# Three turns between the stages of a two-layer decoder: logits moved ahead, transposes taken out, first query passes split

## The chip, the cores and the metric

One core of a Trainium2 chip runs the whole program: TensorE (PE, with its weight loads as PEld), VectorE (DVE), ScalarE (ACT), GpSimd (POOL) and SyncE (SP), which issues most transfers. The metric is the device time of one execution in microseconds, as the median of several runs.

## The reference

Sixteen sequences of 56 tokens with 256 channels go through two decoder layers of three blocks each, every block followed by a residual add and a layer norm. The context has 1500 tokens for each sequence.

```python
x = _layernorm(x + L0_attn(x))            # long convolution with gates
x = _layernorm(x + L0_xattn(x, ctx))      # linear attention over the context, relu features
x = _layernorm(x + L0_ffn(x))             # 8 experts, the best 2 of softmax(x @ wg.T)
x = _layernorm(x + L1_attn(x))            # ternary weights, tokens rounded to 8 bits
x = _layernorm(x + L1_xattn(x, ctx))      # grouped queries, 16 heads of 128, 4 of keys
x = _layernorm(x + L1_ffn(x))             # 16 experts, the best 6
```

In the query projection of L1_xattn, which the change touches, `q = x @ Wq + bq` is split into heads of 128 channels, and each head of each token is divided by the root of its mean square. Float32 products are built from bfloat16 parts: a value is its upper half (high) and the rest (low), and high x high, high x low and low x high are added.

## The kernel before

The tokens stand padded as 8 tiles of 128 rows (two sequences of 64 places each): x_rows holds them by rows, x_chan by channels. A stage writes its result to x_rows and, where the next one wants it, turns it into x_chan: transpose_pe (TensorE, L185) turns a tile by a product with the identity into PSUM, and transpose_copy (ScalarE, L193) copies two tiles at a time to x_chan.

The program is a row of stages: linear_layers (L0_attn, L0_xattn and the keys and states of all sixteen contexts), experts for L0_ffn, ternary_attention, grouped_queries, grouped_context, grouped_output, experts for L1_ffn. Within a stage each engine has its own list of instructions, in the order in which the code writes it, and semaphores tie them together. At a stage's end every engine drains; GpSimd waits for all, lets them go, clears the semaphores of the stage (L94), and one more barrier follows (L95). No instruction of the next stage starts ahead of that.

In linear_layers an order written out by hand mixes context work with the convolution and with the queries of the 8 token tiles. After the last context's state (L783) the last token tile, number 7, goes through the chain alone: attend (L784; products of its query features with the state kvbd, which VectorE has to build first), VectorE's division, attended (turns the rows), ScalarE's copy, output (product with wo), VectorE's residual and variance, GpSimd's power (L560), VectorE's norm, final (turn), ScalarE's copy to x_chan. Between these steps TensorE has the router's logits of the tokens (logits_of, L257: 8 columns for each tile, two products of 128 channels, each of them two passes in float32) for tiles 0 to 2, 3 to 6, and 7 at the end.

In experts the last VectorE step is the norm to x_rows (L161). When the stage is not the last, transposes and copies to x_chan follow (L1307 and L1308 on TensorE, L1345 and L1346 on ScalarE). The stage after it, ternary_attention, reads x_rows; x_chan is written again at its end.

In grouped_queries VectorE makes the low half of the tokens (gq_xl, L1919), and TensorE waits for both channel halves of it (split_ready, L1879). Then for each of 16 heads come two projections, one for each half of the tokens (project, L1845: six products of 448 columns, high and low weights and tokens), the sums of squares (squares, L1853, L1862), and the spreading of the scales one head later (spread, L1874). ScalarE copies each projection and squares it (L1899, L1900), GpSimd splits the squares (gq_sql, L1834) and takes the power (L1840), VectorE scales.

Of the kernel before, what the change touches and what calls it, by code (L numbers as in the profile page):

```python
# [24 lines left out]
NT = TOK // P  # L25
D = 256
KD = D // P
# [304 lines left out]
def linear_layers(env):  # L332
# [22 lines left out]
    with ExitStack() as ctx:  # L355
# [247 lines left out]
        def _(pe):  # L603
# [168 lines left out]
            for s in range(SLOTS):  # L772
# [8 lines left out]
                if s:  # L781
                    state(*divmod(s - 1, NTT))
            state(B - 1, NTT - 1)  # L783
            attend(NT - 1)  # L784
            pe.wait_ge(first_loaded, 32)
            logits_of(env, pe, 8, 0, range(0, 3))
            attended(NT - 1)
            output(NT - 1)
            logits_of(env, pe, 8, 0, range(3, NT - 1))
            final(NT - 1)  # L790
            pe.wait_ge(fin.chan_ready, NT)
            logits_of(env, pe, 8, 0, (NT - 1,))
# [295 lines left out]
def experts(env, tag, E, TOPK, renorm, names, last, tw=None):  # L1088
# [10 lines left out]
    with ExitStack() as ctx:  # L1099
# [143 lines left out]
        @block.tensor  # L1243
        def _(pe):
            def up(n):
                j, u = n // NU, n % NU
                c, h, r = u // 2, u % 2, rows(n)
                if u == 0 and j:
                    pe.wait_ge(w1_ready, j)
                if n == 1:  # L1250
                    pe.wait_ge(x_split, 1)
                if n >= 2:
                    pe.wait_ge(t1_ready, n - 1)
                for a in range(2):
                    at = 2 * P * c + a * r
                    for i, (k, (p1, p2)) in enumerate((k, ab) for k in range(KD) for ab in THREE):
                        w = w1l[j % 2][:, k, at:at + r] if p1 else upper(w1[j % 2][:, k, at:at + r])
                        m = pe.matmul(ps[0:r, bank(n, a), 0:N], w, x_part(p2, k, h), start=(i == 0), stop=(i == 5))  # L1258
                if tw and n == TW_AT:
                    pe.wait_ge(tw_abs, 4)  # L1260
                    m = pe.matmul(ps[:, bank(n, 1), N:N + 4], env.ones[:, :], tw.total[:, :], start=True, stop=True,
                                  skip_group_check=True)
                m.then_inc(up_ps, 1)

            def down(n):
                j, u = n // NU, n % NU
                c, h, r = u // 2, u % 2, rows(n)
                if u == 0:
                    pe.wait_ge(w2_ready, j + 1)
                pe.wait_ge(gl_ready, n + 1)  # L1270
                for d in range(KD):
                    at = slice(d * P, (d + 1) * P)
                    for i, (p1, p2) in enumerate(THREE):
                        w = w2l[0:r, j % 2, c, at] if p1 else upper(w2[0:r, j % 2, c, at])
                        m = pe.matmul(ps[:, 2 * h + d, 0:N], w, gl[0:r, u, :] if p2 else g_high(r, u),  # L1275
                                      start=(j == 0 and c == 0 and i == 0), stop=(j == NP2 - 1 and c == 2 and i == 2),
                                      skip_group_check=True)
                m.then_inc(down_ps, 1)

            for n in range(UNITS):  # L1280
                if n < UNITS:
                    up(n)
                if n == 1:
                    pe.wait_ge(wt_ready, 1)
                    for t in range(NT):
                        m = pe.transpose(ps[0:E, 1 + t // 4, t % 4 * P:(t % 4 + 1) * P], wt[:, t, :], env.ident[:, :])
                        if t % 4 == 3:
                            m.then_inc(wtt_ps, 1)
                if NU <= n < UNITS:
                    down(n - NU)  # L1290

            def back_to_rows(h):
                pe.wait_ge(y_chan, 2 * h + 2)
                for t in half_of(h):
                    if t >= 4:
                        pe.wait_ge(norm.y_used, t - 3)
                    for k in range(KD):
                        m = pe.transpose(ps[:, 4 + t % 4, k * P:(k + 1) * P], yp[:, k, t * P:(t + 1) * P], env.ident[:, :])
                    m.then_inc(norm.y_ready, 1)

            pe.wait_ge(t1_ready, UNITS)
            for u in (0, 2, 4, 1, 3):
                down(UNITS - NU + u)
            back_to_rows(0)
            down(UNITS - 1)
            back_to_rows(1)
            if not last:  # L1307
                transpose_pe(env, pe, norm, env.x_rows, (0, 1))  # L1308

        @block.scalar  # L1310
        def _(act):
            router.exps(act)

            def silu(n):
                r = rows(n)
                act.wait_ge(up_ps, n + 1)
                if n >= 2:
                    act.wait_ge(t1_ready, n - 1)
                act.activation(sa[0:r, n % 2, :], ps[0:r, bank(n, 0), 0:N], ACT.Silu).then_inc(sa_ready, 1)

            def high(n):
                u, r = n % NU, rows(n)
                act.wait_ge(g_ready, n + 1)
                if n >= NU:
                    act.wait_ge(down_ps, n - NU + 1)
                act.activation(gh[0:r, u, :], g[0:r, u, :], ACT.Copy).then_inc(gh_ready, 1)

            for n in range(UNITS + 4):
                if n < UNITS:
                    silu(n)  # L1330
                if n == 1:
                    for h in range(2):
                        act.wait_ge(wtt_ps, h + 1)
                        act.activation(wtt[:, h * N:(h + 1) * N].rearrange("p (b s) -> p b s", s=S),
                                       compact(ps[0:E, 1:3, :].rearrange("p a n -> p (a n)"), h),
                                       ACT.Copy).then_inc(wtt_copied, 1)
                if n >= 4 and not VIEWG:
                    high(n - 4)
            act.wait_ge(zero, 1)
            for i in range(4):  # L1340
                h, d = i // 2, i % 2
                act.wait_ge(down_ps, UNITS - 3 * (1 - h))
                act.activation(compact(yp[:, d, :], h), ps[:, i, 0:N].rearrange("p (b s) -> p b s", s=S),
                               ACT.Copy).then_inc(y_chan, 1)
            if not last:  # L1345
                transpose_copy(env, act, norm, env.x_chan, (0, 1))  # L1346

        @block.vector
        def _(v):
# [397 lines left out]
GH = 16  # L1747
# [29 lines left out]
def grouped_queries(env):  # L1777
# [8 lines left out]
    with ExitStack() as ctx:  # L1786
# [56 lines left out]
        @block.tensor  # L1843
        def _(pe):
            def project(i):  # L1845
                h, f = i // 2, i % 2
                if i >= 4:
                    pe.wait_ge(q_copied, i - 3)
                for n, (k, (a, b)) in enumerate((k, ab) for k in range(KD) for ab in THREE):
                    m = pe.matmul(ps[:, i % 4, 0:N], weights(a, k, h), tokens(b, k, f), start=(n == 0), stop=(n == 5))  # L1850
                m.then_inc(q_ps, 1)

            def squares(h):  # L1853
                if h:
                    pe.wait_ge(var_ready, h)
                pe.wait_ge(sq_low, 2 * h + 2)
                for f in range(2):
                    i = 2 * h + f
                    for t in range(4):
                        at = slice(t * QT, (t + 1) * QT)  # L1860
                        for part in range(2):
                            m = pe.matmul(ps[0:QT, 4, 4 * f + t:4 * f + t + 1],  # L1862
                                          sql[:, i % 4, at] if part else upper(sq[:, i % 4, at]), one16[:, :],
                                          start=(part == 0), stop=(part == 1))
                m.then_inc(ss_ps, 1)

            def spread(h):
                pe.wait_ge(rs_ready, h + 1)
                for f in range(2):
                    i = 2 * h + f  # L1870
                    if i >= 3:
                        pe.wait_ge(qn_ready, i - 2)
                    for t in range(4):
                        m = pe.transpose(ps[:, 5 + i % 3, t * QT:(t + 1) * QT],  # L1874
                                         rs[:, h % 2, 4 * f + t:4 * f + t + 1].broadcast_to([QT, P]),
                                         env.ident[0:QT, 0:QT])
                    m.then_inc(rb_ps, 1)

            pe.wait_ge(split_ready, KD)  # L1879
            pe.wait_ge(one_ready, 1)  # L1880
            for h in range(GH + 2):
                if h < GH:
                    project(2 * h)
                    project(2 * h + 1)
                if 1 <= h <= GH:
                    squares(h - 1)
                if h >= 2:
                    spread(h - 2)
# [767 lines left out]
```

## Time and profile before

| | |
|---|---|
| median of 3 runs | 2301.66 us (2297.78 to 2302.22) |
| the profiled execution's own time | 2298.78 us |
| its span, first to last instruction | 2297.0 us |
| PE busy | 2111.7 us, 92% |
| PEld busy | 1667.1 us, 73% |
| DVE busy | 1575.0 us, 69% |
| POOL busy | 1562.3 us, 68% |
| ACT busy | 1185.7 us, 52% |

Times of rows are counted from the span's start. The profile was taken of one execution; its own time lies within the three runs' range. A row of the timeline has the start, the busy time, the engine, the line of the kernel, the operation, what it writes and reads, and how many instructions it merges; in brackets stands how long the engine was idle before it and what ended that. PE rows follow one another at intervals shorter than their length, since matmuls are pipelined. A row marked q (POOLq, PEldq) is of the engine's sequencer: waits, drains and semaphores.

### The profile page before, as it was taken

What the parts mean: (1) busy time and instruction counts of PE and PEld (TensorE: products, weight loads), DVE (VectorE), ACT (ScalarE), POOL (GpSimd) and SP (SyncE); (2) the same over time, 40 slices, a digit from 0 to 9 for tenths busy, and PEclk for the clock granted to TensorE, in tenths of its full rate; (3) what the DMA queues carried; (4) which work ended last, traced back from release to release, by engine and by line L of the source; (5) the groups of instructions that cost most, each with busy time, mean ns of one, the idle gap of its engine ahead of it and who ended that gap; (6) DMA issues with size and microseconds to landing.
All of it is one profiled execution on the core that took longest, in us unless ns stands there. A gap on an engine that the chain in (4) does not pass through costs nothing. (4 is left out here: it accounts for less than half of the span.)

```text
span 2297.0 us, 58050 instructions
## 1 busy us (share of the span) xinstructions
PE 2111.7 (92%) x24253; PEld 1667.1 (73%) x24318; DVE 1575.0 (69%) x3108; ACT 1185.7 (52%) x2152; POOL 1562.3 (68%) x1366
## 2 busy tenths in 40 slices
PE   6988889999879569899999999999999999988997
PEld 4666667777745346688888888888888888865554
DVE  5899898777746785566766766666667667664334
ACT  5767676777611327555555555555555555521111
POOL 5334334333235437799999999999999999973664
PEclk9999999999979779999999999999999999998999
DMA  6454554545341100000000000000000000101441
GB/s 182 138 152 127 162 173 134 161 124 161 84 132 52 56 1 28 34 29 29 29 2 29 29 29 29 29 5 26 29 29 29 29 22 9 30 24 49 153 122 35
DMA packets 91466, 156.15 MB, mean 68 GB/s; under 512 B 14673, under 2 KB 70702, under 8 KB 91206
## 3 DMA queue, kind: packets, MB, share of 16 engines
q1 hardware_dynamic: 85062, 140.14, 20.0%
q0 software_dynamic: 6144, 12.30, 2.2%
q8 instruction: 193, 3.16, 0.6%
q14 instruction: 67, 0.55, 0.1%
HBM read 89.94 MB, written 25.58 MB: 50 GB/s over the span
## 5 line engine op out<-in xcount | busy, mean ns | idle before, releaser
L2340 DVE SCALAR_TENSOR_TENSOR gc_s<-ps,gc_rk,shared_low 128x224 f32<-128x224 f32 x768 | 304.8, 446 | 227.4 <-PE ps L2162 223.8
L545 POOL TENSOR_TENSOR ll_cl<-ll_c,ll_ch 128x1000 bf16<-128x1000 f32 x48 | 106.3, 2214 | 345.6 <-ACT ll_ch L806 345.6
L2083 POOL TENSOR_TENSOR gc_pl<-gc_s 128x896 bf16<-128x896 f32 x192 | 322.1, 1692 | 7.8 <-ACT gc_s L2286 7.7
L2275 ACT ACTIVATE x_chan<-ps,cols 128x512 f32<-128x512 f32 (+1 forms) x192 | 130.0, 677 | 344.4 <-PE ps L2128 344.3
L2179 PE MATMUL ps<-gc_vf,gc_s 128*112 128x129 bf16 x1536 | 286.5, 225 | 0.0
L2179 PE MATMUL ps<-gc_vf,gc_pl 128*112 128x129 bf16 x1536 | 284.3, 222 | 0.0
L2140 PE MATMUL ps<-shared_w,shared_raw 128*128 128x128 bf16 x4608 | 283.6, 218 | 0.2 <-ACT gc_kf L2276 0.2
L2179 PE MATMUL ps<-gc_vl,gc_s 128*112 128x128 bf16 x1536 | 283.7, 219 | 0.0
L2140 PEld LDWEIGHTS ps<-shared_w,shared_raw 128*128 128x128 bf16 x4608 | 270.6, 96 | 13.6 <-ACT gc_kf L2276 0.6
L2128 PE MATMUL ps<-shared_raw,shared_w 128*128 128x512 bf16 (+1 forms) x1088 | 261.5, 375 | 8.6 <-POOL gc_vf L2067 5.2
L2286 ACT ACTIVATE gc_s<-gc_s 128x896 f32<-128x896 f32 x192 | 183.0, 953 | 146.3 <-DVE gc_s L2374 143.4
L931 DVE SCALAR_TENSOR_TENSOR ll_fl<-ps,ll_fh 125x512 bf16<-125x512 f32 x384 | 246.5, 684 | 4.3 <-ACT ll_fh L810 3.8
L2072 POOL TENSOR_TENSOR shared_first<-x_chan 128x512 bf16<-128x512 f32 (+1 forms) x192 | 196.2, 1022 | 67.9 <-ACT x_chan L2275 67.9
L2162 PE MATMUL ps<-qbuf,gc_kf 128*128 128x224 bf16 x1536 | 242.0, 259 | 0.4 <-DVE gc_s L2340 0.4
L810 ACT ACTIVATE ll_fh<-ps 125x512 bf16<-125x512 f32 x384 | 214.3, 597 | 33.2 <-PE ps L633 31.4
L2374 DVE TENSOR_TENSOR gc_s<-gc_s,ps 128x896 f32<-128x896 f32 x192 | 201.6, 1079 | 27.3 <-PE ps L2196 27.3
L2355 DVE TENSOR_TENSOR ps<-gc_s,ps 128x448 f32<-128x448 f32 x320 | 199.4, 623 | 9.2 <-DVE ps L2355 0.5
L2179 PEld LDWEIGHTS ps<-gc_vl,gc_s 128*112 128x112 bf16 x1536 | 202.6, 132 | 0.0
L2179 PEld LDWEIGHTS ps<-gc_vf,gc_s 128*112 128x112 bf16 x1536 | 201.3, 131 | 0.0
L2094 POOL TENSOR_TENSOR gc_vl<-gc_vf 128x512 bf16<-128x512 f32 x192 | 199.9, 1041 | 0.0
L2179 PEld LDWEIGHTS ps<-gc_vf,gc_pl 128*112 128x112 bf16 x1536 | 199.4, 130 | 0.0
L2162 PE MATMUL ps<-qbuf,shared_first 128*128 128x224 bf16 x768 | 198.7, 259 | 0.0
(286 smaller groups left out, 5486.4 us busy)
## 6 DMA issues: line engine op xcount, KB each, us to landing
ll_c<-in_ctx_t SPq DMA_DIRECT2D x48, 500.0 KB, 6.7
ll_kk<-ll_kh SPq DMA_DIRECT2D x384, 62.5 KB, 2.4
shared_raw<-ctx_split SPq DMA_DIRECT2D x32, 750.0 KB, 5.4
ll_kk<-ll_kl POOLq DMA_DIRECT2D x192, 62.5 KB, 2.3
ctx_split<-ll_ch SPq DMA_DIRECT2D x48, 250.0 KB, 6.1
ctx_split<-ll_cl SPq DMA_DIRECT2D x48, 250.0 KB, 6.7
e_wtb<-e_rows SPq DMA_DIRECT2D x16, 448.0 KB, 5.2
shared_raw<-e_rows SPq DMA_DIRECT2D x8, 448.0 KB, 5.1
```

Of the source, the lines that this page charges most:

```text
L810: act.activation(fh[:, t % 2, c, :], ps[0:TT, F_BANK + c, :], ACT.Relu).then_inc(f_hi, 1)
L931: v.scalar_tensor_tensor(fl[:, t % 2, c, :], ps[0:TT, F_BANK + c, :], 0.0, fh[:, t % 2, c, :], ALU.max, ALU.subtract).then_inc(f_ready, 1)
L2072: pool.tensor_tensor(sql[:, group(g)], sq[:, group(g)], sqh[:, group(g)], ALU.subtract).then_inc(sq_ready, 1)
L2083: pool.tensor_tensor(pl[:, h, lo:hi, :], s[:, h, lo:hi, :], high_of(h, lo, hi, 0, QN), ALU.subtract).then_inc(p_ready, 1)
L2094: pool.tensor_tensor(vl[:, h, at, :], vf[:, h, at, 0:GD], vh[:, h, at, 0:GD], ALU.subtract).then_inc(v_ready, 1)
L2128: m = pe.matmul(ps[:, BANK[g % 2], 0:wide(g)], (wh, wl)[p1][:, 0, c, k * GD:(k + 1) * GD], chl[:, x, p2, c, group(g)], start=(n == 0), sto ...
L2140: m = pe.matmul(ps[:, BANK[(g + 1) % 2], t % GT * GD:(t % GT + 1) * GD], chl[:, x, p1, c, t * P:(t + 1) * P], (wh, wl)[p2][:, 1, c, k * GD ...
L2162: m = pe.matmul(ps[:, SC_BANK[j % 2], o:o + QN], (kh, kl)[p1][:, k % 2, t * P:(t + 1) * P], qbuf[:, b + 1, p2, k * QN:(k + 1) * QN], start ...
L2179: m = pe.matmul(ps[0:HQ, PV_BANK, f * 130:f * 130 + val.shape[-1]], part, val, start=(t == 0 and f == 0 and i == 0), stop=(t == NTT - 1), ...
L2340: m = v.scalar_tensor_tensor(s[:, k % 2, t, :].rearrange("p (a q) -> p a q", q=S), ps[:, SC_BANK[j % 2], o:o + QN].rearrange("p (a q) -> p ...
L2355: v.tensor_tensor(run, pair, run, ALU.max).then_inc(run_own, 1)
L2374: v.tensor_tensor(s[:, unit[1] % 2, at, :], s[:, unit[1] % 2, at, :], bcast(ps[:, MAX_BANK, 0:QN], 1, CT), ALU.subtract).then_inc(d_ready, 1)
```

## The change

There are three edits. In linear_layers the wait for the router's weights and the logits of tiles 0 and 1 stand ahead of the last attend, tiles 2 and 3 behind it, and 4 to 6 behind output. In experts the transposes at the end of a stage that is not the last are gone, with their copies. In grouped_queries the first head's two projections are made by project_first: for both token halves the products with high tokens first (four each), then the wait for the low half, then the products with low tokens (two each). The two results lie open side by side in PSUM banks 0 and 1. All other heads are as before, and the number of products is the same.

```diff
@@ -781,12 +781,13 @@
                     state(*divmod(s - 1, NTT))
             state(B - 1, NTT - 1)
+            pe.wait_ge(first_loaded, 32)
+            logits_of(env, pe, 8, 0, range(0, 2))
             attend(NT - 1)
-            pe.wait_ge(first_loaded, 32)
-            logits_of(env, pe, 8, 0, range(0, 3))
+            logits_of(env, pe, 8, 0, range(2, 4))
             attended(NT - 1)
             output(NT - 1)
-            logits_of(env, pe, 8, 0, range(3, NT - 1))
+            logits_of(env, pe, 8, 0, range(4, NT - 1))
             final(NT - 1)
@@ -1304,8 +1305,6 @@
             back_to_rows(1)
-            if not last:
-                transpose_pe(env, pe, norm, env.x_rows, (0, 1))
@@ -1342,8 +1341,6 @@
                                ACT.Copy).then_inc(y_chan, 1)
-            if not last:
-                transpose_copy(env, act, norm, env.x_chan, (0, 1))
@@ -1850,6 +1847,20 @@
+            def project_first():
+
+                for low in range(2):
+                    if low:
+                        pe.wait_ge(split_ready, KD)
+                    for f in range(2):
+                        passes = [(k, a) for k in range(KD) for a, b in THREE if b == low]
+                        for n, (k, a) in enumerate(passes):
+                            m = pe.matmul(ps[:, f, 0:N], weights(a, k, 0), tokens(low, k, f),
+                                          start=(not low and n == 0), stop=(low == 1 and n == len(passes) - 1),
+                                          skip_group_check=True)
+                        if low:
+                            m.then_inc(q_ps, 1)
@@ -1876,10 +1887,10 @@
-            pe.wait_ge(split_ready, KD)
+            project_first()
             pe.wait_ge(one_ready, 1)
             for h in range(GH + 2):
-                if h < GH:
+                if 0 < h < GH:
                     project(2 * h)
                     project(2 * h + 1)
```

## Rows read from the trace of the kernel before

**Rows 1.** the chain that ended last, in order of time: start, us, line, count

```profile
2131.61 2.35 PE ps L1258 x12
```

**Rows 2.** timeline, TensorE's matmuls, 635.3 to 650 us: start, us, instruction, count [idle before]

```profile
635.37 0.18 PE L647 MATMUL ps<-ll_vb,ll_fl 125*128 125x33 bf16 x1
637.17 2.34 PE L724 MATMUL ps<-ll_kvbd,ll_qf 128*64 128x34 f32 x32 [1.63 <-issue]
639.45 2.73 PE L257 MATMUL ps<-shared_wg,x_chan 128*128 128x8 f32 x12
```

**Rows 3.** timeline, VectorE and GpSimd, same stretch

```profile
640.79 0.43 DVE L1037 TENSOR_TENSOR ll_at<-ll_num,ll_rec 128x256 f32<-128x256 f32 x1
...
646.65 0.57 POOL L560 TENSOR_TENSOR rstd<-var,minus_half 128x1 f32<-128x1 f32 x1 [29.32 <-DVE var L955]
```

**Rows 4.** busy time by stretch: us, busy of each engine (instructions), then clock, DMA, GB/s

```profile
635.00:638.20 3.20, 1.57 (x38) 1.49 (x38) 2.02 (x6) 0.00 (x0) 0.00 (x0) 1.00 0.00 0
638.50:650.50 12.00, 11.03 (x50) 9.70 (x49) 3.15 (x10) 0.77 (x2) 0.57 (x1) 0.50 0.00 0
792.00:808.00 16.00, 11.39 (x112) 7.74 (x112) 14.71 (x23) 6.11 (x9) 16.00 (x16) 1.00 0.00 1
860.00:863.50 3.50, 3.50 (x16) 2.96 (x16) 2.29 (x7) 1.75 (x3) 0.94 (x1) 0.50 0.00 0
863.50:866.90 3.40, 0.20 (x2) 0.00 (x0) 1.60 (x3) 0.64 (x2) 0.11 (x1) 1.00 0.00 0
867.00:873.70 6.70, 5.87 (x16) 2.33 (x17) 3.13 (x3) 2.32 (x4) 0.93 (x1) 0.50 0.00 0
880.00:932.00 52.00, 51.54 (x472) 36.51 (x470) 32.35 (x65) 42.37 (x79) 45.84 (x41) 1.00 0.09 31
```

**Rows 5.** instructions of line 355 (stage end): us min/median/max in ns, first and last start

```profile
L355 POOLq EVENT_SEMAPHORE  x2: 17/17/17, 653.2 to 653.3; - x2
...
L355 POOLq DRAIN  x1: 6572/6572/6572, 646.6 to 646.6; - x1
...
L355 PEldq DRAIN  x1: 1037/1037/1037, 649.5 to 649.5; - x1
```

**Rows 6.** timeline, all engines, end of the first expert stage and start of the next

```profile
754.62 2.83 DVE L161 TENSOR_SCALAR x_rows<-z,mv,rstd 128x256 f32<-128x256 f32 x8
...
758.89 0.60 ACT L193 ACTIVATE x_chan<-ps 128x512 f32<-128x512 f32 x1 [0.26 <-PE ps L185]
...
760.43 1.22 DVE L1666 TENSOR_REDUCE row_max<-x_rows 128x4 f32<-128x1024 f32 x1 [2.98 <-PEq L95]
...
767.71 1.04 PE L1470 MATMUL ps<-ident,shared_low 128*128 128x128 bf16 x8 [8.85 <-DVE shared_low L1678]
```

**Rows 7.** instructions of line 1099 (both expert stages' ends; the first start is the first stage's)

```profile
L1099 POOLq DRAIN  x2: 1346/1346/1346, 754.8 to 2289.4; - x2
L1099 DVEq DRAIN  x2: 1415/1415/1415, 756.1 to 2290.8; - x2
```

**Rows 8.** timeline, TensorE's matmuls, start of the grouped query stage

```profile
859.99 3.71 PE L185 MATMUL ps<-ident,x_rows 128*128 128x128 f32 x16 [4.86 <-DVE x_rows L161]
867.83 0.55 PE L1850 MATMUL ps<-x_chan,shared_raw 128*128 128x448 bf16 x1 [4.13 <-DVE gq_xl L1919]
...
871.91 0.95 PE L1850 MATMUL ps<-x_chan,shared_raw 128*128 128x448 bf16 x2
...
875.32 0.16 PE L1862 MATMUL ps<-gq_one,gq_sq 128*112 128x1 bf16 x1
```

**Rows 9.** timeline, VectorE, ScalarE and GpSimd, same stretch

```profile
865.43 2.35 DVE L1919 TENSOR_TENSOR gq_xl<-x_chan 128x1024 bf16<-128x1024 f32 x2
...
870.29 0.64 ACT L1899 ACTIVATE gq_q<-ps,cols 128x448 f32<-128x448 f32 x1 [5.96 <-PE ps L1850]
...
870.82 0.63 ACT L1900 ACTIVATE gq_sq<-ps,cols 128x448 f32<-128x448 f32 x1
...
871.53 0.93 POOL L1834 TENSOR_TENSOR gq_sql<-gq_sq 128x448 bf16<-128x448 f32 x1 [6.17 <-ACT gq_sq L1900]
```

## The prediction

> **What bounds the kernel now.** I read the page first. TensorE is busy 92% of the span. The chain that ended last is, in order of time, a string of pieces of the last expert stage like the one at 2131.61 us [rows 1], and says nothing of the three places that the change touches, so each is read from its own timeline [rows 2, 3, 6, 8, 9]. What counts at a place is who arrives last at the barrier that ends the stage, or which engine then sets the pace, and not the share of busy time. The three places are the end of the linear layer stage (635 to 654 us), the end of the first expert stage (751 to 760 us) and the start of the grouped query stage (865 to 876 us). Everything between them keeps its instructions and moves as a block.
>
> **Edit A, logits in the waits (L784 to L793).** The last state matmul ends at 635.37 + 0.18 = 635.55 us, and TensorE then stands until 637.17, because VectorE has to copy and add the state [rows 2]. The change puts the logits of tiles 0 and 1 there. Twelve passes of logits at the slow clock take 639.45 to 642.18, a step of 0.213 us, so a tile of four passes costs 0.85 us and two cost 1.70 at the slow clock, or about half of it at the full clock that holds there [rows 2, 4]. The hole is 1.62 us wide. It covers them at the full clock; at the slow clock 0.1 us would stick out in front of attend. Their tokens were turned long before, and the weights' semaphore (first_loaded) was set by loads of the eighth context, so the wait moved forward holds up nothing.
>
> Behind attend the old kernel queues three tiles, and the turning of the last query's rows starts its weight load when they are through, at about 641.82 (639.45 + 12 x 0.213 = 642.0 less the overlap of a load), although VectorE ended that query at 640.79 + 0.43 = 641.22 [rows 2, 3]. With two tiles there the logits issue until 639.45 + 8 x 0.213 = 641.15, so the turn starts at about 641.27, when its input is there. That gives **0.55 us**. The step behind it is the same: output, residual, variance, then GpSimd's power at 646.65.
>
> What ends the stage is not TensorE. TensorE's drain is over at 649.5 + 1.04 = 650.5 us, but GpSimd's drain begins at 646.6, with the power, and takes 6.57 us, until 653.2; the barrier's next event stands at 653.2 [rows 5]. So what the last turn of rows gains, with three tiles of logits ahead of it and not four, is covered by a slack of 2.7 us and cost and bring nothing. Only the shift of the power counts, if the drain has a length of its own: 0.55 us. At the ends of the expert stages, behind a power over four columns, GpSimd's drain takes 1.35 us [rows 7]; here some 6 us stand behind the power's 0.57 [rows 3, 5], and no row shows a cause. If its end hangs on something else, A is worth nothing. Upward, 10 of attend's 32 passes run at the slow clock, at 0.107 us a pass where the fast ones take 0.058; with the full clock held through it another 0.5 would go. Range of A: -0.1 to 1.0 us, and I take 0.55, as the drain's start stands with the power.
>
> **Edit B, no transposes (L1307 and L1308, L1345 and L1346).** The last row tile is normalised at 754.62 + 2.83 = 757.45 us. Sixteen passes of transposes and four copies by ScalarE follow, and the last copy ends at 758.89 + 0.60 = 759.49 [rows 6]. VectorE's drain is over at 756.1 + 1.42 = 757.5, GpSimd's at 754.8 + 1.35 = 756.1 [rows 7]. The next stage reads x_rows, and nothing in it reads x_chan before its own end writes it. So VectorE becomes the last and the barrier moves by 759.49 - 757.45 = **2.04 us**. From the barrier on both kernels start alike: row_max begins at 760.43, 0.94 after the last copy [rows 6]. Bounds 1.9 to 2.1: VectorE's end is followed by the same semaphore steps. TensorE's next work comes at 767.71, after 8.85 us of waiting, so the transposes hand it no clock that could be lost [rows 6].
>
> **Edit C, first query passes (L1879 to L1885).** The barrier frees the engines at about 865.28 (VectorE's first long step starts at 865.43, behind one of 128x1), but TensorE waits 4.13 us (from its last work, across the barrier) for the low halves gq_xl, which VectorE makes from 865.43 to 867.8 [rows 8, 9]. Eight of the twelve passes of the first two results need only high tokens. They can start at about 865.28, **2.55 us** earlier than 867.83. At the step of the slow clock (867.83 to 871.91 for eleven passes, 0.371 us) eight take 2.97, until 868.25; the low halves are there at 867.8, so the new wait costs nothing. The twelve end at 869.73 where they ended at 872.28.
>
> The order has a price: the first result is whole after ten passes and not after six. ScalarE starts on it at 869.22 where it started at 870.29, only 1.07 us earlier. Does that bind? ScalarE needs 0.53 us a step, so its fourth starts at 870.81 and ends at 871.44; GpSimd, 0.09 us later, takes 0.93 for the second split, until 872.46 [rows 9]. TensorE wants it for the squares, which start at 875.32 now and at 872.77 then. Covered, with 0.3 us to spare. After that TensorE sets the pace of the stage, busy 51.54 of 52 us [rows 4], so the lead lasts to its end; the loads for the next stage hang on the same results and move with them. Value 2.55; its bounds are 1.07 (the first result's lead binds after all) and 3.6 (below).
>
> **A rule against a row.** From 860.0 to 863.7 TensorE does nothing but transposes, and by their end the granted clock goes from 0.50, 1.2 GHz, to 1.00, 2.4 GHz. With no work behind them it is back at 0.50 when the matmuls begin at 867.83 [rows 4, 8]. The Trainium skill's "TensorE: Matmul & The Clock Gate", section "Part 4: PE-mode transpose", says that the full clock doesn't engage for transposes. By that rule edit C would always start at half clock, with 2.55 us as its best; by the trace the transposes of the stage before can hand over a full clock, now that only 1.6 us lie between. That is rival 1.
>
> **Sum.** 0.55 + 2.04 + 2.55 = 5.14 us. Against the profiled execution's own 2298.78 us (span 2297.0 and 1.78 around it) that is 2293.64. This execution lies 2.88 below the median of the three runs, 2301.66, and within their 2297.78 to 2302.22. For the median I take 2301.66 - 5.14 = **2296.5 us**, 0.22% less. A measurement of this kernel tells about 0.2%, 4.6 us, from no change, so the forecast sits just beyond what can be told.
>
> **Rivals.** 1: *the full clock is handed over*. Eight passes at 0.196 (twelve in 2.35 us in the same shape at full clock [rows 1]) end at 866.85, TensorE waits for the low halves, and the twelve end at 868.6. ScalarE's first step is then at 868.44, the second split is ready at 871.68, and the squares start there, 3.6 us earlier. Total 6.2, 2295.5 us. For it: the clock was full at 865.28 in this trace. Against: a short burst with a gap on both sides. 2: *GpSimd's drain doesn't follow the power*. A is worth 0, total 4.59, 2297.1 us. For it: a length of 6.57 us that no neighbour has. Against: its start coincides with the power's [rows 3, 5]. 3: *the clock comes up early in both*. In this trace it came 5.9 us after the first matmul, at 873.7; at the transposes it came 3.5 us after the first [rows 4, 8]. With 3.5 us both times, 9.4 matmuls run slowly and 14.6 at 0.196. The old squares would wait for the second split until 874.26, the new ones until 872.37 (counted as above through ScalarE and GpSimd), so C gives 1.9, total 4.5, 2297.2 us. 4: *slower*. The attention stage between B and C has pauses of TensorE, and an earlier start may let the clock fall in them. From 792 to 808 TensorE is busy 11.39 us at full clock [rows 4], at most doubled at half. To be slower by 4.6 us this must eat 5.14 + 4.6 = 9.7 of those 11.4 us, nearly all of them on the path; the time would be 2306.3 or more.
>
> **How the numbers follow.** Chances: forecast 0.59, rival 1 0.13, rival 2 0.12, rival 3 0.12, rival 4 0.04. The bounds of the three edits give -0.1 + 1.9 + 1.07 = 2.9 to 1.0 + 2.1 + 3.6 = 6.7 us, 2298.8 to 2295.0. The three runs reach from 3.9 below to 0.6 above their median, and this spread belongs to the kernel after too, so the range is 2291.5 to 2300.0. Faster by over 0.2% means below 2297.06: 0.6 of the forecast, 0.8 of rival 1, half of rivals 2 and 3 (their values lie on the line), in all 0.57. Slower 0.03, the rest, 0.40, within.
>
> **What would show it.** A: the turn's weight load 0.5 us closer behind the state's end, and the barrier still set by a GpSimd drain of 6.6 us. B: no transposes (L185) or copies (L193) near 755 to 759, VectorE's drain last. C: a first query matmul within 0.1 us of the barrier, no wait of TensorE on gq_xl longer than 1 us, squares 2.5 us sooner after the barrier. Wrong would be a longer GpSimd drain, a later first split by GpSimd that TensorE waits for, or the lead gone by the end of the query stage.

## The result and the profile after

| | before | after |
|---|---|---|
| median, kernels timed together | 2298.05 us (10 runs) | 2291.66 us (10 runs, 2285.41 to 2294.64) |
| ratio | | 0.9970, 95% interval 0.9958 to 0.9982 |
| span of the profiled execution | 2297.0 us | 2290.8 us |
| its own time | 2298.78 us | 2292.61 us |

The change saves 0.30% (0.18 to 0.42): 6.9 us by the ratio, 6.4 by the medians. The forecast was 2296.5 us; the measured 2291.66 is 4.8 us below it, at the low edge of its range.

**Edit A.** The timeline of TensorE in the kernel after, where [rows 2] stand:

```profile
631.30 0.18 PE L647 MATMUL ps<-ll_vb,ll_fl 125*128 125x33 bf16 x1
631.33 1.04 PE L257 MATMUL ps<-shared_wg,x_chan 128*128 128x8 f32 x8
633.11 2.64 PE L724 MATMUL ps<-ll_kvbd,ll_qf 128*64 128x34 f32 x32 [0.74 <-issue]
635.68 1.88 PE L257 MATMUL ps<-shared_wg,x_chan 128*128 128x8 f32 x8
637.50 0.69 PE L655 MATMUL ps<-ident,ll_at 128*128 128x128 f32 x2
```

and of VectorE and GpSimd, as in [rows 3]:

```profile
637.02 0.42 DVE L1038 TENSOR_TENSOR ll_at<-ll_num,ll_rec 128x256 f32<-128x256 f32 x1
...
642.14 0.57 POOL L560 TENSOR_TENSOR rstd<-var,minus_half 128x1 f32<-128x1 f32 x1 [27.93 <-DVE var L956]
```

The first two tiles of logits fill the wait ahead of attend (L724), two more stand behind it, and the turn of the last query's rows (L655) starts 0.06 us after its input is there (637.44). From the last pass of attend to the turn it takes 2.05 us where it took 2.81, 0.76 less. But attend itself takes longer, 2.64 us for its 32 passes where it took 2.34: the clock falls to half 2.48 us behind the last state product (L647), before 2.86. Counted from that product, which is ahead of everything that the edit moves, the turn comes after 6.20 us (637.50 - 631.30) and came after 6.66, and GpSimd's power after 10.84 and came after 11.28: **0.44 us**. The stage's end, by line 355, answers to [rows 5]:

```profile
L355 POOLq EVENT_SEMAPHORE  x2: 17/17/17, 648.7 to 648.8; - x2
...
L355 POOLq DRAIN  x1: 6574/6574/6574, 642.1 to 642.1; - x1
...
L355 PEldq DRAIN  x1: 1040/1040/1040, 644.4 to 644.4; - x1
```

GpSimd's drain again takes 6.57 us, from the power on, while TensorE is through at 645.4.

**Edits B and C.** The end of the first expert stage and TensorE around the start of the grouped queries:

```profile
750.44 2.83 DVE L161 TENSOR_SCALAR x_rows<-z,mv,rstd 128x256 f32<-128x256 f32 x8
754.24 1.22 DVE L1663 TENSOR_REDUCE row_max<-x_rows 128x4 f32<-128x1024 f32 x1 [0.96 <-PEq L95]
```

```profile
856.00 3.48 PE L185 MATMUL ps<-ident,x_rows 128*128 128x128 f32 x16 [4.87 <-DVE x_rows L161]
861.08 1.74 PE L1858 MATMUL ps<-x_chan,shared_raw 128*128 128x448 bf16 x8 [1.59 <-PEq L95]
863.62 0.93 PE L1858 MATMUL ps<-gq_xl,shared_raw 128*128 128x448 bf16 x4 [0.80 <-DVE gq_xl L1930]
...
867.69 0.21 PE L1873 MATMUL ps<-gq_one,gq_sq 128*112 128x1 bf16 x1 [0.82 <-POOL gq_sql L1831]
```

A stage's barrier is here the moment at which its clearing starts (L94), some 0.7 us ahead of the next stage's first instructions. From the last norm to it it takes 0.25 us where it took 2.27: **2.02 us** for B. In C the eight passes with high tokens start as soon as the barrier lets them and take 1.74 us, 0.196 each: that is the full clock, and TensorE then waits 0.80 us for the low half. The busy times by stretch, once for [rows 4] at that place and once for the whole stage from barrier to barrier, of before and then of after:

```profile
867.07:873.57 6.50, 5.74 (x16) 2.33 (x17) 3.06 (x3) 2.20 (x4) 0.93 (x1) 0.50 0.00 0
864.57:940.45 75.88, 67.42 (x576) 46.26 (x576) 44.84 (x85) 52.70 (x96) 55.44 (x49) 0.92 0.06 22
```

```profile
862.85:869.35 6.50, 4.92 (x37) 2.74 (x38) 3.23 (x4) 4.30 (x8) 3.85 (x4) 1.00 0.00 0
860.35:932.77 72.42, 64.88 (x576) 45.27 (x576) 44.83 (x85) 52.32 (x96) 55.74 (x49) 0.96 0.07 22
```

The same 576 products take 3.46 us less, and 6.5 us that began 2.5 us after the barrier went from half clock (1.2 GHz) to full (2.4 GHz). **3.46 us** for C. The three places give 0.44 + 2.02 + 3.46 = 5.92 us, against 6.17 between the two profiled executions and 6.9 by the ratio of ten runs each.

That these agree is partly luck. The ternary attention stage is not edited at all, and yet it took 104.85 us before and 106.83 after. And the linear stage came out 4.5 us shorter where A explains 0.44; the last state product, ahead of the edit, already came 4.07 us earlier:

```profile
0.00:653.40 653.40, 565.56 (x6992) 450.09 (x6992) 521.66 (x972) 444.69 (x872) 241.21 (x313) 0.96 0.49 140
...
759.72:864.57 104.85, 64.46 (x539) 43.06 (x540) 83.70 (x195) 33.67 (x59) 46.98 (x42) 0.73 0.09 31
```

```profile
0.00:648.89 648.89, 560.15 (x6992) 444.85 (x6992) 521.05 (x972) 443.97 (x872) 241.83 (x313) 0.97 0.49 141
...
753.52:860.35 106.83, 67.94 (x540) 44.17 (x540) 84.29 (x195) 33.71 (x59) 46.87 (x42) 0.71 0.09 31
```

So two kinds of measurement follow: the place in a profile, and the total over 5 to 12 runs, each beside 17 to 30 runs of the kernel before. The runs of one kernel spread by 1.4 to 4.3 us (one standard deviation). One execution of e6_AB (3462 us at a granted clock of 0.55) and one of e8_warm (3680 us at 0.73) were in a slow state and are left out of the ratios.

### The profile page after: what moved, and what is told of

Same layout as the page of the kernel before. It is cut to its first block and busy times, and to the rows that moved or that the text cites. A ratio compares the mean times of both kernels' runs of the same rounds, so it can differ in the third digit from the quotient of the medians.

```text
span 2290.8 us, 58076 instructions
## 1 busy us (share of the span) xinstructions
PE 2105.2 (92%) x24302; PEld 1656.9 (72%) x24302; DVE 1577.3 (69%) x3108; ACT 1181.7 (52%) x2148; POOL 1562.4 (68%) x1366
## 5 line engine op out<-in xcount | busy, mean ns | idle before, releaser
L2139 PE MATMUL ps<-shared_raw,shared_w 128*128 128x512 bf16 (+1 forms) x1152 | 275.4, 376 | 4.9 <-POOL gc_vf L2078 4.9
```

Of the source, the lines that this page charges most:

```text
L2139: m = pe.matmul(ps[:, BANK[g % 2], 0:wide(g)], (wh, wl)[p1][:, 0, c, k * GD:(k + 1) * GD], chl[:, x, p2, c, group(g)], start=(n == 0), sto ...
```

## The experiments

**Each edit alone.** e1_A is the kernel before with the first hunk of the diff, e2_B with the second and third, e3_C with the rest.

> The kernel before with edit A alone (two tiles of logits ahead of the last attend, two behind it). Theory 1, the edits add up: from the last attend matmul to GpSimd's power 6.7 us as in the profile of after and not 7.4 as before, GpSimd's drain again 6.57 us from the power on, the stage 0.5 to 0.8 us shorter; the median 0.6 us below before, which the timing can't tell from no change. Theory 2, the drain's end is tied to something else: the drain longer by what the power gained, nothing saved.

> The kernel before with edit B alone (no transposes and copies at the first expert stage's end). Theory 1: the barrier comes 2.0 us sooner behind the last norm (0.2 us behind VectorE's drain), the attention stage behind it as long as before at an equal clock; median 2.0 us less. Theory 2, the attention stage gives it back, since in the profile of after it is 1.98 us longer than in before (106.8 against 104.8 us from barrier to barrier): the stage is longer than 106 us here too and the median is unchanged.

> The kernel before with edit C alone (project_first). Theory 1: the first query matmul within 0.1 us of the barrier; if the clock is at half there, squares 2.5 us sooner after the barrier than before's 10.07 us, if the transposes hand over the full clock, 3.4 us sooner as in after; the query stage 72.4 to 73.4 us from barrier to barrier where before has 75.9; median 2.5 to 3.5 us less. Theory 2, the lead is luck of the clock: with the clock at half at the start the stage takes 75 us or more.

A: ratio 0.9998 (0.9985 to 1.0011), and from attend's last pass to the turn 2.05 us as in the whole change. B: 0.9976 (0.9964 to 0.9988), norm to barrier 0.25 us. C: 0.9993 (0.9980 to 1.0005), query stage 72.43 us, and the clock at 1.00 through its start. Every place moved as in the whole change, but the totals didn't follow the places: B 5.5 us, not 2.0, C 1.6 us, not 3.5.

**GpSimd's drain**, in the whole change.

> The kernel after with one drain of GpSimd more in linear_layers, behind its split of the expert weights at about 617 us, where it is idle for 29 us. Theory 1, the 6 us behind the power are owed once by the first drain behind GpSimd's own DMA issues: the new drain takes them beside other work, the one at the stage's end is over soon after the power (0.7 to 1.4 us), TensorE's drain then ends the stage and it is 3.2 us shorter (648.7 against TensorE's 645.5 in the profile of after); median 3.2 us below after, about 9.5 below before. Theory 2, they belong to that place (one column, stage's end): the last drain is 6.57 us again, nothing gained.

```diff
                 pool.tensor_tensor(sh.w1l[:, k, :], sh.w1[:, k, :], upper(sh.w1[:, k, :]), ALU.subtract)
+            pool.drain()
             power(fin, NT - 1, NT, 2)
```

0.9935 (0.9918 to 0.9952), 2287.32 us. By line 355 of this kernel, and line 600, the added drain:

```profile
L355 POOLq DRAIN  x1: 671/671/671, 642.0 to 642.0; - x1
L355 PEldq DRAIN  x1: 1038/1038/1038, 644.4 to 644.4; - x1
```

```profile
L600 POOLq DRAIN  x1: 10557/10557/10557, 609.4 to 609.4; - x1
```

The drain at the stage's end shrinks from 6.57 to 0.67 us. The long one (10.56 us, until 620.0) now runs while GpSimd waits for the last token tile, and the barrier comes 3.54 us behind the power instead of 6.75: **3.21 us**. TensorE's drain, over at 645.4, now sets it.

**Early start, or order of the passes?** e7_order has the passes of project_first in their new order, but all behind the low tokens. Run with it: the change itself, A and B together, and the early drain with products in TensorE's pause ahead of the last transposes.

```diff
+            pe.wait_ge(split_ready, KD)
             project_first()
```

> The changed kernel with TensorE waiting for the low tokens ahead of the first passes too: the order of the passes stays, the early start goes. If the early start carries the gain of the third part because it takes over the full clock from the transposes, the clock falls to half here as before, the stage takes 75.9 us instead of 72.4, and the total is 3.5 us above the changed kernel (ratio to before 0.9988). Rival: the early start is worth only its own passes at half clock, 2.5 us, and the clock is the same in both: stage 75.0 us or less and total 2.5 us above. A second rival, that the split order itself brings the gain: stage stays at 72.4 us.

0.9987 (0.9975 to 0.9999), query stage 75.81 us:

```profile
859.46 3.17 PE L1858 MATMUL ps<-x_chan,shared_raw 128*128 128x448 bf16 x8 [4.13 <-DVE gq_xl L1931]
```

```profile
855.99:858.39 2.40, 0.00 (x0) 0.00 (x0) 1.47 (x3) 0.00 (x0) 0.11 (x1) 1.00 0.00 0
```

The clock was full in the 2.4 us around the barrier, while TensorE had nothing to do, and the eight passes, 2.5 us later, took 3.17 us and not 1.74. The order brings nothing (75.81 us against 75.78 with A and B alone); the early start brings all of it, 2.5 us by starting earlier and the rest by catching the full clock.

> The changed kernel as it is, on the chip of the runs beside it, so that the parts can be set against the whole. If the three parts add up as their places show (0.8 us at the last context query, 2.0 us of transposes, 3.5 us of first passes, 6.2 us together), it is 6 us below the kernel before, ratio 0.9973. If the change loses part of that elsewhere, it is 3 us below or less, ratio 0.9987 or more.

> Logits moved and transposes out, first head's passes as before. If the parts add, it is 2.8 us faster than before (ratio 0.9988) and 3.5 us slower than the changed kernel, and at the second barrier the clock falls to half about 2.4 us behind it and is back 9.2 us behind it, with some 12 us at half clock in the grouped query stage. Rival: the transposes' removal is worth about 5 us in the total, as its run alone gave it, and then this kernel is 5 to 6 us faster (0.9976) and the first passes add nothing.

The change again: 0.9963 (0.9947 to 0.9978), stage 72.43 us. A and B: 0.9969 (0.9956 to 0.9982), stage 75.78 us, the clock falling and rising as expected. The places hold, and the rival's total holds as well. e7_order and e6_AB should have the same total by their places, yet their ratios are 0.9987 and 0.9969: so far apart can two such totals lie.

> The changed kernel with GpSimd's early drain, and eight products of 512 columns into a free bank ahead of the transposes that end the ternary stage, where TensorE otherwise waits nearly 5 us at half clock; nothing reads them. If what ran ahead of the transposes sets the clock there, the clock is full when they start, the 16 transposes take about 2.3 us instead of 3.5, and the ternary stage is 0.8 to 1.2 us shorter; total 1 us below the early drain alone (about 9 us below before, ratio 0.996). Rival: the transposes wait for the norm's tiles and the copies set the end, so that the stage is shorter by under 0.3 us; or the clock, once raised there, falls again within the first passes of the next stage, which then takes more than 73 us.

```diff
                 m.then_inc(post.y_ready, 1)
+            for _ in range(8):
+                pe.matmul(ps[:, 7, :], tw.w16[:, 3, 0, 0:P], xc[:, 0, 0:HALF], start=True, stop=True)
             transpose_pe(env, pe, post, env.x_rows, (0, 1))
```

0.9958 (0.9946 to 0.9971). The clock rose behind the products but had fallen when the transposes ran: they took 3.38 us (3.48 in the change), and the ternary stage 106.1 us. Nothing is gained over the early drain alone (0.9935, and 0.9946 in a second run below). That is the rival's result, but not by its reasons: the clock was lost ahead of the transposes already.

**The surprising totals again, and the early drain by itself** (the same edit in the kernel before).

> The removal of the transposes alone, a second time, since its total came out 5.3 us below before where the stage's end shows 2.0 us. If the edit is worth what its place shows and the rest was spread between executions, the mean lies 2 us below before (ratio 0.9991, and the two runs together about 0.9984). If it is worth more somewhere else, the ratio is again near 0.9976.

> The split first passes alone, a second time, since its total came out 0.9 us below before where the stage shows 3.5 us. If the stage's gain reaches the end, the mean lies 3.5 us below before (ratio 0.9985); if it is given back behind the stage, the ratio is again 0.9993 or more. In the profile the stage takes 72.4 us in both cases.

> The changed kernel with GpSimd's early drain, a second time. The stage's end showed 3.2 us from the power to the barrier less than without it, so by its place it lies 3.2 us below the changed kernel, 9.4 us below before (ratio 0.9959); by its first run's total (0.9935) it would be 15 us below before.

> The kernel before with GpSimd's early drain and nothing else. If GpSimd's stage-end drain is a debt of its earlier work that can be paid at any idle moment, the time from the power to the stage's barrier falls from 6.75 us to about 3.5 us here too, and the total by 3.2 us (ratio 0.9986). Rival: a drain issued early is paid again at the stage's end, or the drain stands in the way of the work behind it: no gain from the power to the barrier.

B again 0.9974 (0.9963 to 0.9985), C 0.9996 (0.9982 to 1.0009), the early drain in the change 0.9946 (0.9924 to 0.9967), alone in the kernel before 0.9978 (0.9962 to 0.9993), with 4.05 us from power to barrier instead of 6.75: the long drain can be taken early there too, for 2.70 us by its place and 5.1 by its total (interval 1.6 to 8.7). B's excess came out again. And C's second profile shows passes at half clock. The eight passes, the whole stage, and the 2.4 us around the barrier:

```profile
860.31 3.14 PE L1861 MATMUL ps<-x_chan,shared_raw 128*128 128x448 bf16 x8 [1.59 <-PEq L95]
```

```profile
859.58:932.95 73.37, 66.96 (x576) 46.48 (x576) 44.97 (x85) 52.37 (x96) 55.43 (x49) 0.92 0.06 22
859.38:861.78 2.40, 1.47 (x5) 0.59 (x6) 1.47 (x3) 0.00 (x0) 0.11 (x1) 0.50 0.00 0
```

Here the transposes of the stage before did not raise the clock: it stayed at 0.50 through them and until 4.05 us behind the barrier. The passes ran at half clock and the stage took 73.37 us, 2.51 less than the 75.88 of before, whose clock however came up only 9.2 us behind the barrier. It is the only one of the ten profiles with C that does so (nine have 72.42 or 72.43). Of all twenty profiles, the transposes raised the clock in 17; the other two without C (e13_same, e17_fill) came up 7.3 and 8.4 us behind the barrier.

**An offset, activity or time, and pairs.** e14_idle has B, and ScalarE makes time pass in place of the transposes; e15_BC and e16_AC leave one edit out.

> The kernel before once more, as one of the kernels compared. Without an offset of the comparison the ratio is 1.000 within 0.0013. If kernels compared come out lower whatever they hold, it is 0.999 or less, and all the other totals are to be raised by that.

> The transposes at the first expert layer's end are out as in the removal alone, but ScalarE waits for the last norm and then copies three blocks of 512 elements for each partition from x_rows to x_chan, which nobody reads, so that the stage's end stands about 2 us behind the norm as before, without TensorE. If only the time counts, the total is that of before (ratio 1.000 within 0.001). If TensorE's transposes there cost more than their 2 us, by what they do to the clock behind them, about 3.5 us of gain stay (ratio 0.9985).

```diff
             if not last:
-                transpose_copy(env, act, norm, env.x_chan, (0, 1))
+                act.wait_ge(norm.x_ready, NT)
+                for u in range(3):
+                    act.activation(env.x_chan[:, :, u * 2 * P:(u + 1) * 2 * P], env.x_rows[:, 2 * u:2 * u + 2, :],
+                                   ACT.Copy)
```

> Transposes out and first passes split, logits as before. By the places, 2.0 and 3.5 us: 5.5 us below before, ratio 0.9976. By the single totals, 5.7 and 1.3 us: 7.0 us, 0.9970. If the whole change's 7.5 us comes without the logits too, it is 0.9967.

> Logits moved and first passes split, transposes as before. By the places, 0.8 and 3.5 us: 4.3 us below before, ratio 0.9981. By the single totals, 0 and 1.3 us: ratio 0.9994 or more.

The kernel before against itself 0.9999 (0.9987 to 1.0011): no offset. Idle 0.9991 (0.9979 to 1.0004), its barrier 1.92 us behind the norm: by the mean, most of B's gain goes when the time is filled without TensorE. But the interval reaches both values, so this run doesn't decide between time and TensorE's activity. BC 0.9968 (0.9956 to 0.9981), AC 0.9988 (0.9977 to 1.0000). Fitting one value for each edit to the ten ratios of A, B, C, their pairs and the whole (of 2299 us) gives A 0.8 +- 1.7, B 5.7 +- 1.4, C 1.4 +- 1.5 us; with e7_order counted as one more run of A and B it is 0.2, 5.4 and 1.9. So A's total fits its place, B is worth 3.7 us more than its place, and C about 2 less, its 3.46 lying just outside the interval.

**Short and long expert stages.** Barrier to barrier, both expert stages are sometimes 2 us (the first) or some 3 us (the last) longer, and those have a fall of the clock some 26 us behind their start. The last stage in e16_AC and then in e5_after: 3.4 us of each, and how long TensorE waited ahead of the first down product (the experts' second product):

```profile
2124.81:2128.21 3.40, 2.25 (x7) 0.93 (x8) 3.40 (x5) 0.00 (x0) 3.40 (x3) 0.51 0.96 259
```

```profile
2125.96 0.53 PE L1276 MATMUL ps<-e_g,e_w 128*128 128x448 bf16 x1 [3.78 <-DVE e_gl L1367]
```

```profile
2119.60:2123.00 3.40, 3.40 (x20) 1.69 (x18) 1.94 (x4) 0.54 (x1) 3.40 (x4) 1.00 0.18 69
```

```profile
2118.08 0.36 PE L1276 MATMUL ps<-e_g,e_w 128*128 128x448 bf16 x1 [1.12 <-DVE e_gl L1363]
```

Behind both waits stands the transfer of the experts' weights for each token, which lands 2.7 us later into the stage in e16_AC (its stage: 195.4 us; e5_after: 190.2):

```profile
2123.12 2.21 POOL L1229 TENSOR_TENSOR e_g<-e_t,e_wtb 128x448 f32<-128x448 f32 x2 [15.46 <-DMA e_wtb<-e_rows]
```

```profile
2115.23 3.71 POOL L1229 TENSOR_TENSOR e_g<-e_t,e_wtb 128x448 f32<-128x448 f32 x3 [12.79 <-DMA e_wtb<-e_rows]
```

The last two kernels put work into that wait.

```diff
                     pe.wait_ge(w2_ready, j + 1)
+                if n == 0:
+                    for _ in range(6):
+                        pe.matmul(ps[:, 0, 0:N], upper(w2[:, 0, 0, 0:P]), x_part(0, 0, 0), start=True, stop=True,
+                                  skip_group_check=True)
                 pe.wait_ge(gl_ready, n + 1)
```

> The kernel before with six products of 448 columns (1.2 us at full clock), which nobody reads, ahead of TensorE's wait for the first down product in both expert stages, where it waits 1.8 to 3.8 us. If that wait brings the fall of the clock 26 us behind each stage's start, the fall is gone from both, the stages take about 104 and 189 to 190 us, and the total is some 3 us lower on the average and less spread (ratio 0.9987, against falls in 5 of 8 profiles at 2.3 and 2.7 us). If the fall has another cause, it stays in about half of the executions and the total is unchanged (1.000).

> The changed kernel with the early drain and the same six products. Without transposes the fall was seen in 2 of 10 profiles for each stage, so only 1 us is to be had: ratio 0.9940, against 0.9935 and 0.9946 of the early drain without them. If the six products stand in the way where the wait is short (1.1 us), the two stages become 0.1 to 0.5 us longer. Rival: the products save as much here as in the kernel before, 3 us, ratio 0.993.

In the kernel before 0.9989 (0.9978 to 1.0001); with the change and the early drain 0.9934 (0.9918 to 0.9951), median 2284.05 us. The same part of the last stage in e17_fill stays at full clock, although TensorE still waits 2.01 us behind the products, and so do the other three stages of the two kernels:

```profile
2119.55 1.35 PE L1272 MATMUL ps<-x_chan,e_w 128*128 128x448 bf16 x6
2122.91 0.37 PE L1279 MATMUL ps<-e_g,e_w 128*128 128x448 bf16 x1 [2.01 <-DVE e_gl L1370]
```

```profile
2124.47:2127.87 3.40, 3.40 (x19) 1.71 (x18) 2.01 (x4) 0.54 (x1) 3.40 (x3) 1.00 0.12 45
```

Without the products the fall is there in 10 of 16 stages of kernels that keep the transposes (e14_idle, which fills their time, counted with them; 8 of 14 without it) and in 4 of 20 without transposes. At these rates four stages without a fall would come up by chance in about one case of eleven, and the totals (2.5 +- 2.6 us in the kernel before, nothing beside 0.9935 and 0.9946 with the change and the drain) reach from no gain to all of it: that the products prevent the fall is not shown.

Falls that are rarer by 0.42 in each stage, at 2 and 3 us, would be worth 0.42 x 5 = 2.1 of B's 3.7 us beyond its place. The stages themselves show less: on the average of the ten profiles without transposes, against the seven with them, the first expert stage is 2.6 us shorter (2.0 of it B's place), the last 1.1 shorter, and the attention stage 0.5 longer, together 1.2 us beyond the place. In the last stage the wait itself differs: 1.1 to 1.4 us in eight of the ten profiles without the transposes, 1.8 to 3.8 in the seven with them and in e14_idle. Why, and why falls are rarer in the first expert stage too, 75 us ahead of where the transposes were, stays open, and so do the rest of B's excess and where C's missing 2 us go.

The fastest kernel is the change with the early drain, with or without the fill: 0.9934 with it, 0.9935 and 0.9946 without. By these means they lie 2 to 4 thousandths below the change (0.9970 and 0.9963), where the drain's place gives 1.4; their intervals overlap in part with the change's.

## Why the prediction was right or wrong

**The starting point failed**, and it is the largest part of the miss in microseconds. The prediction took the sum from the median of three runs, 2301.66 us. With ten runs beside the kernel after it is 2298.05, and the five comparisons with 17 to 30 runs gave 2297.9 to 2300.6. That is 3.6 of the 4.8 us. The profiled execution's 2298.78 was 0.7 off, and the text had it in hand.

**Edit C is the term of the sum that failed**, in its size. The prediction had the eight passes at 0.371 us each, the step of the half clock, and the gain at 2.55 us. They run at 0.196, the gain is 3.46, and the squares start 7.35 us behind the barrier instead of 10.75, 3.40 earlier. This is rival 1, given 0.13 (3.6 us, squares 3.6 us earlier), down to the wait for the low half. Its argument for it, that the clock was full at 865.28, deserved more than 0.13: in the row the clock stays full until 866.9, and the new passes would run from about 865.28 on. The argument against it, that a short burst with a gap on both sides doesn't hand its clock on, came up in none of ten profiles: in the one with passes at half clock the burst hadn't raised it. The rest of rival 1's figure misses by 0.14 to 0.2 us: GpSimd's first split took 1.30 us and not 0.93. VectorE was converting weights beside its first 0.5 us; that this is why wasn't tested.

```profile
L1831 POOL TENSOR_TENSOR gq_sql<-gq_sq x2: 927/1114/1301, 865.4 to 866.7; 128x448 bf16<-128x448 f32 x2
```

TensorE then stands 0.82 us ahead of the squares for the second split, where the forecast had 0.3 us to spare. Rival 3 (the clock up early in both, 1.9 us) is at most rare: its nearest pair is e10_C's 73.37 against the 75.39 of e13_same, 2.02 us; the other kernels without C have 75.47 to 75.93.

**The rule and the row.** The stage before shows again what [rows 4] did: transposes alone, and the clock full when they end. The Trainium skill's "TensorE: Matmul & The Clock Gate", section "Part 4: PE-mode transpose", says that the full clock doesn't engage for them; here the measurement decides: the transposes raised the clock in 17 of twenty profiles, and in nine of ten with C the passes behind them ran on at it.

**Edit A held, with two errors inside.** Behind attend the turn's weight load came 0.55 us sooner (2.60 us behind attend's last pass before, 2.05 after), as predicted. But its product came 0.76 sooner, since before it had followed its load by 0.21 us. Against that attend, which the prediction took as unchanged, lost 0.30 to the clock. Together 0.46 at the turn and 0.44 at the power, against 0.55. Whether the moved logits bring the earlier fall of the clock is open. From the last state product to the power, the ten profiles without A have 10.82 to 11.70 us, mean 11.27, and the ten with it 10.15 to 10.93, mean 10.63. The drain's start moved with the power and its length stayed, 6.57 us: rival 2 falls, e4_drain included, where the long drain was only taken earlier. The total, 0.8 +- 1.7 us, can't tell A's gain from nothing.

**Edit B held at its place**, 2.02 us for 2.04, with VectorE as the last. But the sentence that "everything between them keeps its instructions and moves as a block" failed: the instructions stay, their times don't, and the total of B alone is 5.7 +- 1.4 us. So behind the rough agreement of the places' 5.92 us with the 6.9 measured stand two differences of opposite sign, B's excess and C's lack, neither of them explained.

**Rival 4** named the right kind of thing, pauses that change the clock of untouched stages. The attention stage did come out 2 us longer in the profile after (106.83 against 104.85). But 106.6 to 106.9 came up without B and C too (e1_A, e13_same), and on the average of the profiles the expert stages moved more, towards faster.

## What to carry to other kernels

Work that starts right behind a burst of TensorE can run on at the clock that the burst raised (nine of ten profiles here), so a start that is 2.5 us earlier can be worth 3.5; look for the granted clock at the moment of the new start, not at that of the old one. Look at the drain that ends a stage last: where its engine idles ahead of the barrier, an explicit drain there can take over its length. Measure a place from the last instruction that the edit can't have touched, or a loss between the edit and the mark is missed, as with attend. And with changes of 0.1% a profile of the place says more than the total, while the total says what the place can't: time three kernels with one edit each and the pairs before the sum of the places is believed.

## What the hardware showed that was not expected

- GpSimd's drain takes about 6 us once after this stage's work: 6.57 at the end, or 10.56 when issued with two splits still to run, of which 6.0 lie behind their end. It takes 0.67 when another was issued 32 us before. GpSimd issues 192 transfers in this stage; that these transfers make the drain long is a guess, not tested.
- Ahead of the first down product, eleven waits of 1.12 to 1.95 us left the clock full; of 24 waits from 1.98 to 3.78 us, 14 went with 3.4 us or more at half clock and 10 did not. With six products ahead of waits of 1.27 to 2.01 us it stayed full four times of four, which chance could also give.
- Behind 2.6 to 5.5 us of idle time, sixteen transposes alone raised the clock from 0.50 to 1.00 in 17 of twenty profiles, by their end or about half a us behind it, and left it at 0.50 in three.
- The clock fell again under idle time behind eight wide products (e8_warm) before the next burst 2.6 us later could use it.
